# Attention scores and maxima in 32-row tiles of TensorE, one value product per key tile, keys laid out through DRAM

**Profile.** The page is one execution under the profiler, slowest core; times in us unless marked ns, Lnnn a source line. Parts: engine busy times, 40 slices in busy tenths (PEclk is TensorE's granted clock), DMA queues, the critical chain, the costliest instruction groups (busy, mean ns, idle before and its releaser), DMA issues.

```text
span 1016.3 us, 21720 instructions
## 1 busy us (share of the span) xinstructions
PE 911.3 (90%) x7093; PEld 414.3 (41%) x7093; DVE 693.2 (68%) x1427; ACT 629.0 (62%) x1072; POOL 642.8 (63%) x751
## 2 busy tenths in 40 slices
PE   6757779999999999999999999999987888998892
PEld 3644333433433433433433433433334344444451
DVE  4577787787777777777777777776546655556644
ACT  3122128678778778778778778776775556666661
POOL 5777856585586586586586587543235466666664
PEclk9657889999999999999999999999999999999997
DMA  5000430203202202202202204101010111111001
GB/s 133 1 1 1 114 81 2 74 2 74 74 2 73 73 0 73 73 6 67 73 13 60 73 20 115 44 14 31 2 51 1 65 64 64 59 37 64 32 1 33
DMA packets 27063, 46.67 MB, mean 46 GB/s; under 512 B 5394, under 2 KB 15354, under 8 KB 27010
## 3 DMA queue, kind: packets, MB, share of 16 engines
q1 hardware_dynamic: 27010, 46.02, 16.7%
HBM read 26.16 MB, written 0.87 MB: 27 GB/s over the span
## 4 chain that ended last, share of the span: by engine, by line
PE 60%; POOL 12%; issue 11%; DVE 7%; ACT 4%; POOLq 2%; DMA 2%; DVEq 1%; SPq 1%; ACTq 0%
PE PS L1461 16%; PE PS L1428 14%; PE PS L1446 14%; POOL hlo L720 7%; PE PS L1297 4%; PE PS L1299 3%; PE PS L1298 3%; DVE mxs L1183 2%; PE PS L1310 2%; POOL wlo L712 1%; POOL tsm L540 1%; PE PS L1363 1%; DVE xe L1217 1%; DMA cb<-comb 1%; ACT exact L771 1%
## 5 line engine op out<-in xcount | busy, mean ns | idle before, releaser
L1183 DVE TENSOR_REDUCE mxs<-PS 128x1 f32<-128x481 f32 (+3 forms) x624 | 397.5, 654 | 127.2 <-PE PS L1428 98.8
L840 ACT ACTIVATE pr<-PS 128x800 f32<-128x800 f32 (+1 forms) x384 | 320.8, 837 | 144.9 <-PE PS L1446 141.6
L1428 PE MATMUL PS<-khi,qbd 128*128 128x481 f16 (+3 forms) x624 | 234.4, 378 | 10.4 <-DVE mxs L1183 10.1
L1461 PE MATMUL PS<-pr,vs 128*18 128x200 f32 x3072 | 205.9, 340 | 3.7 <-ACT pr L840 3.4
L1446 PE MATMUL PS<-qs,ks 109*128 109x400 f16 (+1 forms) x768 | 195.9, 336 | 0.0
L720 POOL TENSOR_TENSOR hlo<-hh,hhi 128x400 f16<-128x400 f32 x128 | 126.9, 1002 | 95.3 <-ACT hhi L902 95.2
L608 POOL TENSOR_TENSOR xlo<-exact,xhi 128x512 f16<-128x512 f32 (+1 forms) x48 | 52.9, 1103 | 138.5 <-ACT exact L763 138.5
L1231 DVE TENSOR_TENSOR hh<-sg,PS 128x400 f32<-128x400 f32 x128 | 72.4, 567 | 95.0 <-ACT sg L909 87.9
L1428 PEld LDWEIGHTS PS<-khi,qbd 128*128 128x128 f16 (+1 forms) x624 | 60.8, 98 | 123.1 <-issue 62.3
L1461 PEld LDWEIGHTS PS<-pr,vs 128*18 128x18 f32 x3072 | 51.8, 96 | 123.9 <-issue 102.3
L909 ACT ACTIVATE sg<-PS 128x400 f32<-128x400 f32 x128 | 63.8, 498 | 47.1 <-PE PS L1299 47.0
(11 more groups left out here) (215 smaller groups left out, 1573.1 us busy)
## 6 DMA issues: line engine op xcount, KB each, us to landing
ks<-khi SPq DMA_DIRECT2D x128, 90.2 KB, 3.1
ct<-in_ctx SPq DMA_DIRECT2D x16, 704.0 KB
ks<-klo SPq DMA_DIRECT2D x64, 90.2 KB, 2.2
cb<-comb SPq DMA_DIRECT2D x6, 800.0 KB, 4.1
wst<-in_L_ffn_Wg SPq DMA_DIRECT2D x8, 256.0 KB, 2.9
wst<-in_L_ffn_Wu SPq DMA_DIRECT2D x8, 256.0 KB, 3.0
wst<-in_L_ffn_Wd SPq DMA_DIRECT2D x8, 256.0 KB, 3.8
cb<-comb SPq DMA_DIRECT2D x2, 600.0 KB, 5.3
```

Of the source, the lines that this page charges most:

```text
L840: nc.scalar.activation(pr[h][0:w, :, :, :].rearrange("p g h q -> p g (h q)"), score[h][0:w], ACT.Exp, scale=SCALE).then_inc(exp_done, 1)
L1183: nc.vector.reduce_max(mxs[s][0:w, rt, c:c + 1], mxp[unit_slot(s, unit)][0:w, 0:CHW[c]], AXL.X)\
L1428: nc.tensor.matmul(mxp[unit_slot(s, unit)][0:w, 0:CHW[c]], rows, khi[s][:, CHO[c]:CHO[c] + CHW[c]], start=True, stop=True).then_inc(mx_fil ...
L1461: last = nc.tensor.matmul(pvp[32 * c:32 * c + 2 * VW, 2 * N * h:2 * N * (h + 1)], vs[s][:, place:place + 2, :].rearrange("p g i -> p (g i) ...
```

**Starting point.**

| what | before |
|---|---|
| time, median of three | 1023.39 us |
| the profiled execution | span 1016.3 us |
| busy share of the span | TensorE 90%, VectorE 68%, GpSimd 63%, ScalarE 62% |
| score products (L1446) | 768, mean 336 ns |
| maximum products (L1428) | 624, mean 378 ns |
| value products (L1461) | 3072, mean 340 ns, up to four at a time |
| maximum reductions on VectorE (L1183) | 624, mean 654 ns |
| exponentials on ScalarE (L840) | 384, mean 837 ns |
| weight loads for score products from 380 to 540 us | 204, two in a step |
| TensorE busy from 60 to 100 us and from 740 to 1016 us | 21.97 of 40.00 us and 223.64 of 276.00 us |

**Task.**

```python
qn = _layernorm(q, qln_g, qln_b)                 # q: (16, 100, 128)
q_ = qn @ Wq.T
kk = _layernorm(k, kvln_g, kvln_b) @ Wk.T        # k = v = ctx: (16, 1444, 128)
vv = _layernorm(v, kvln_g, kvln_b) @ Wv.T
qh = q_.reshape(b, lq, 16, 8)
kh = kk.reshape(b, lv, 16, 8)
vh = vv.reshape(b, lv, 16, 8)
scores = jnp.einsum('bqhd,bkhd->bhqk', qh, kh) / np.sqrt(8)
attn = jax.nn.softmax(scores, axis=-1)
y = jnp.einsum('bhqk,bkhd->bqhd', attn, vh).reshape(b, lq, 128)
g = jax.nn.sigmoid(qn @ Wg.T + bg)
out = y * g @ Wo.T
```

**Modification.** The scores are now eight products in a step instead of two. Each takes 25 rows (3 x 8 for one head, and one row for the maximum) within a 32-row tile of TensorE, with 100 columns; head 4r+j lies in rows 32j to 32j+24 of plane r, and a step works in two of the four row tiles. The maximum of 32 queries of four heads is a product of 32 rows instead of 128 (the 4 queries of each head that are left over keep a product of 128 rows); their number stays 39. The first of a step's maximum products is issued between the second and the third pair of score products. The value products of both halves of a key tile are issued together, every other step, and four buffers hold the exponentials instead of two. The maxima come into place by a 32x32 transpose on VectorE and two subtractions on GpSimd; a product and its copy ("M0"), four products with a mask and one with a row mask go. Queries and keys reach their rows through DRAM: two stores and twelve loads per batch instead of twelve copies within SBUF. VectorE sets the planes to zero and one at the start, and builds the left-over queries (16 small products) once.

```diff
-                rows = qbd[s][:, :, :].rearrange("p h q -> p (h q)")[:, P * rt:P * rt + w]
-                nc.tensor.matmul(mxp[unit_slot(s, unit)][0:w, 0:CHW[c]], rows, khi[s][:, CHO[c]:CHO[c] + CHW[c]],
-                                 start=True, stop=True).then_inc(mx_filled, 1)
+                keys = slice(CHO[c], CHO[c] + CHW[c])
+                dst = mxp[unit_slot(s, unit)][:, 0:CHW[c]]
+                if tile == RT - 1:
+                    ...
+                else:
+                    r = tile // QT32
+                    part = slice(32 * r, 32 * r + 32)
+                    nc.tensor.matmul(dst, qbd[s][part, tile % QT32, :, :].rearrange("p j i -> p (j i)"), khi[s][part, keys], start=True, stop=True).then_inc(mx_filled, 1)
...
-                for g in range(2):
-                    group = 2 * h + g
-                    last = nc.tensor.matmul(score[h][0:w, g, :], ks[s][:, group, P * kt:P * kt + w],
-                                            qs[s][:, GW * group:GW * group + GW], start=True, stop=True)
+                for r in range(HG):
+                    for g in range(2):
+                        j = 2 * h + g
+                        last = nc.tensor.matmul(score[h][0:w, g, N * r:N * r + N],
+                                                ks[s][32 * j:32 * j + PARTS, r, P * kt:P * kt + w],
+                                                qs[s][32 * j:32 * j + PARTS, r, :], start=True, stop=True)
+                    if r == MAX_AMONG:
+                        among()
                 last.then_inc(scored, 1)
...
-                pe.wait_ge(exp_done, STEPS * n + u + 1)
-                for c in range(HG):
-                    place = kt * H + 2 * (HG * h + c)
+                pe.wait_ge(exp_done, STEPS * n + 2 * kt + 2)
+                for h in range(2):
+                    for c in range(HG):
+                        place = kt * H + 2 * (HG * h + c)
...
-                        wait_past(act, pv_done, STEPS * n + u - 1)
+                        wait_past(act, pv_done, KT * n + u // 2 - 1)
...
-                    for k, part in enumerate((khi, khi, klo)):
-                        for g in range(GR):
-                            sp.dma_start(ks[s][32 * k:32 * k + 32, g, :], part[s][32 * g:32 * g + 32, :])\
-                              .then_inc(ks_in[s], 16)
+                    for i, part in enumerate((khi[s], klo[s])):
+                        sp.dma_start(k_dram[s, i], part[:, :]).then_inc(k_stored, 16)
+                    sp.wait_ge(k_stored, 32 * (n + 1))
+                    for k, i in enumerate((0, 0, 1)):
+                        for j in range(GR):
+                            sp.dma_start(sheets(ks[s], k, j), heads(k_dram[s, i], j)).then_inc(ks_in[s], 16)
...
+            nc.vector.memset(qrows[:, :, :], 0.0)
+            nc.vector.memset(qrest[:, :, :, :], 0.0)
+            nc.vector.memset(mx[:, :, :], 0.0)
+            for s in range(2):
+                last = nc.vector.memset(ks[s][:, :, :], 1.0)
+            last.then_inc(planes_set, 1)
...
-                            nc.vector.reduce_max(mx[:, :], mxs[s][:, :, :], AXL.X).then_inc(max_done, 1)
+                            nc.vector.reduce_max(mx[:, :, 0], mxs[s][:, :, :], AXL.X)
+                            dve.drain()
+                            wait_past(dve, qs_done, n)
+                            nc.vector.transpose(mrow[:, :, :].rearrange("p t i -> p (t i)"),
+                                                mx[:, :, :].rearrange("p t i -> p (t i)")).then_inc(max_done, 1)
...
                     if "C" in has:
-                        score_step(batch, u)
+                        score_step(batch, u, first_unit)
...
-                    if "C" in has and u > 0:
-                        value_step(batch, u - 1)
+                    if "C" in has and u % 2 and u > 1:
+                        value_step(batch, u // 2 - 1)
```

More of the change, by code:

```diff
@@ L141, in decoder_layer @@
     QW = H * N
-    RT = -(-QW // P)
-    LASTR = QW - (RT - 1) * P
+    QT32 = N // 32
+    REST = N - 32 * QT32
+    RT = HG * QT32 + 1
     CH = 3
@@ L147, in decoder_layer @@
     UNITS = RT * CH
-    MROW = 96
-    DEPTH = MROW + RT
+    PARTS = 1 + 3 * DH
+    UNIT = [(tile, c) for cc in range(QT32) for c in range(CH) for tile in (QT32 * r + cc for r in (2, 0, 3, 1))]
+    UNIT += [(RT - 1, c) for c in range(CH)]
     TF = -(-KT // 4)
@@ L163, in decoder_layer @@
     NF = len(fills_of("ABCD"))
-    assert D == P and STEPS == 2 * KT and KC * KCW == S and B % 2 == 0 and GW <= BANK
+    assert D == P and STEPS == 2 * KT and KC * KCW == S and B % 2 == 0 and GW <= BANK and HG * REST <= 32
     def later(batch, k):
@@ L247, in repeat, with heads, sheets @@
         return ap.unsqueeze(1).to_broadcast([n, k, ap.shape[1]])
+    q_dram = nc.dram_tensor("q_dram", (2, P, TOK), F16, kind="Internal").ap()
+    k_dram = nc.dram_tensor("k_dram", (2, 2, P, S), F16, kind="Internal").ap()
+    def heads(part, j):
+        return part.rearrange("(r j d) s -> j d r s", r=HG, d=DH)[j]
+    def sheets(planes, k, j):
+        return planes[32 * j + 1 + DH * k:32 * j + 1 + DH * k + DH, :, :]
     with ExitStack() as ctx:
@@ L307, in decoder_layer @@
         XT = sb("XT", [P, TOK], stack=first)
-        QT = sb("QT", [P, TOK], stack=first)
+        qt_only = ExitStack()
+        QT = sb("QT", [P, TOK], stack=qt_only)
+        qt_only.close()
+        qlo = sb("qlo", [P, 2 * TOK], F16, first)
         KVH = sb("KVH", [N, B, 3 * P], stack=first)
@@ L330, in decoder_layer @@
         klo = [sb(f"klo{i}", [P, S], F16, early) for i in range(2)]
-        qbd = [sb(f"qbd{i}", [P, H, N], F16, early) for i in range(2)]
-        ks = [sb(f"ks{i}", [DEPTH, GR, S], F16, early) for i in range(2)]
+        qbd = [sb(f"qbd{i}", [P, QT32, HG, 32], F16, early) for i in range(2)]
+        ks = [sb(f"ks{i}", [P, HG, S], F16, early) for i in range(2)]
         vs = [sb(f"vs{i}", [P, KT * H, VW], stack=early) for i in range(2)]
-        qs = [sb(f"qs{i}", [DEPTH, RT * P], F16, early) for i in range(2)]
-        pr = [sb(f"pr{i}", [P, 2, HG, N], stack=early) for i in range(2)]
+        qs = [sb(f"qs{i}", [P, HG, N], F16, early) for i in range(2)]
+        pr = [sb(f"pr{i}", [P, 2, HG, N], stack=early) for i in range(4)]
         mxs = [sb(f"mxs{i}", [P, RT, CH], stack=early) for i in range(2)]
-        mx = sb("mx", [P, RT], stack=early)
-        mrow = sb("mrow", [DEPTH, P], F16, early)
+        mx = sb("mx", [P, RT, 32], F16, early)
+        mrow = sb("mrow", [P, RT, 32], F16, early)
         pvs = sb("pvs", [P, GR * N], stack=early)
@@ L368, in decoder_layer @@
         x_in, attn_weights_in, weights_in = sem("x_in"), sem("attn_weights_in"), sem("weights_in")
-        ident_done, consts_done, ct_zeroed, zeros_done, ones_done = (
-            sem(n) for n in ("ident_done", "consts_done", "ct_zeroed", "zeros_done", "ones_done"))
+        ident_done, consts_done, ct_zeroed, zeros_done = (
+            sem(n) for n in ("ident_done", "consts_done", "ct_zeroed", "zeros_done"))
         tok_stats, tok_scale = sem("tok_stats"), sem("tok_scale")
@@ L373, in decoder_layer @@
             sem(n) for n in ("folded", "k_done", "h_scaled", "attn_done", "qn_done"))
-        qhi_done, gate_done, qrows_in = sem("qhi_done"), sem("gate_done"), sem("qrows_in")
+        qhi_done, gate_done, q_stored, qrows_in, k_stored = (
+            sem(n) for n in ("qhi_done", "gate_done", "q_stored", "qrows_in", "k_stored"))
         ctx_in = [sem(f"ctx_in{i}") for i in range(2)]
@@ L378, in decoder_layer @@
         xlo_done, khi_done, klo_done = sem("xlo_done"), sem("khi_done"), sem("klo_done")
+        planes_set, qrest_done = sem("planes_set"), sem("qrest_done")
         qbd_done, qs_done = sem("qbd_done"), sem("qs_done")
-        mx_filled, mx_reduced, max_done, max_stacked = (
-            sem(n) for n in ("mx_filled", "mx_reduced", "max_done", "max_stacked"))
+        mx_filled, mx_reduced, max_done = (sem(n) for n in ("mx_filled", "mx_reduced", "max_done"))
         scored, exp_done, pv_done, pv_copied = (sem(n) for n in ("scored", "exp_done", "pv_done", "pv_copied"))
@@ L459, in _ @@
                 pre.taken(sp, "Q", k)
-            for k, part in enumerate((qhi, qlo, qhi)):
-                for g in range(GR):
-                    sp.dma_start(qrows[32 * k:32 * k + 32, g, :], part[32 * g:32 * g + 32, :]).then_inc(qrows_in, 16)
+            for i, part in enumerate((qhi[:, :], qlo[:, 0:TOK])):
+                sp.dma_start(q_dram[i], part).then_inc(q_stored, 16)
+            sp.wait_ge(planes_set, 1)
+            sp.wait_ge(q_stored, 32)
+            for k, i in enumerate((0, 1, 0)):
+                for j in range(GR):
+                    sp.dma_start(sheets(qrows, k, j), heads(q_dram[i], j)).then_inc(qrows_in, 16)
             def load_expert(pair, s):
@@ L570, in _ @@
             nc.gpsimd.tensor_copy(kvmask[:, P:P + H], kvmask[:, 0:H])
-            for k in range(3):
-                pool.drain()
```

(67 more changed lines are left out.)

71 lines of the change are left out of this document (21 added, 50 removed).

**Outcome.** Run time went up by 10.4%.

The kernel after takes 1132.06 us (median; 1121.08 to 1182.04 in six runs) against 1021.1 us before in the same comparison (1019.04 to 1028.32): a ratio of 1.1041, 95% interval 1.0984 to 1.1098. By the medians it is 111 us slower, and 106 us by the ratio, where 63 us less was forecast. Four of the six runs took 1121 to 1133 us at a mean granted clock of 0.82 to 0.83 and make the ratio; the other two, the profiled one among them (1165.49 us at 0.79), are in the median alone, so the sums of this profile overstate the loss, and its pattern is what is read here.

The account below looks back on a forecast made before the run. The prediction took TensorE to bound the attention phases: 1023 us, less 69 for 4.6 us saved in each of about 15 phases, plus 5 for opening fills and left-over queries, gives about 960 us, range 915 to 1005.

Parts of the forecast that it names:

- TensorE sets the pace of the phases, at full clock: Attention phases before the change: TensorE busy 159.59 of 160 us at full granted clock, VectorE 122.62, ScalarE 120.52.
- The sum of 31.5 us of TensorE a phase: Attention phase after the change: TensorE's need with cheaper scores, values and maxima, against 37.6 us a phase before.
- The row tiles overlap mostly, at 0.3 us a step: Score products: row tiles mostly overlap, 0.3 us a step, so scores fall from 8.4 to about 7 us a phase.
- The strongest way to the other side: Scores: no overlap, weight loads exposed, 0.6 us a step, kernel about 1050 us; slower by over 1% had chance 0.07.
- Eight serial small products would cost 0.48 us: Score step on TensorE: small products follow every 0.06 us, so eight serial make 0.48 us, two at a time 0.24.
- The maximum banks on VectorE will make TensorE wait, and a phase takes 33 us: Attention phases: VectorE's two maximum banks make TensorE wait, so a phase takes 33 us, 4.6 less than before.
- A phase costs what its work costs: Attention phase on TensorE: cost built from scores, values, maxima and fills, with no term for the code.
- Pairing the value steps saves 1.5 us a phase: Value products: half the changes between kinds of product go, about 0.1 us each, so values fall by some 1.5 us.
- The opening costs about 5 us more: Start of the kernel: VectorE's fills and the left-over queries together cost about 5 us.
- Key transfers through DRAM have a phase of slack: Key transfers: moving the keys through DRAM has a phase of slack; no cost was added for it.

**Why the prediction was wrong.**

The main cause of the 111 us is TensorE's clock. With scores and maximum products both over 32 of the array's 128 rows, TensorE was granted half clock, 1.2 GHz, even where it was never idle. The kernel before with nothing but its score and maximum products cut to 32 rows had TensorE busy for 1073.68 of 1076 us at a granted clock of 0.51, and took 1512.36 us instead of about 1021. In the kernel after the clock was granted at 0.75 over the attention phases of its profiled execution, against 1.00 before. With its score and maximum products taken over all 128 rows again, all else as changed, it took 1084.74 us instead of 1132.06 and had 0.97. So the net loss to the row tiles is 47 us, after whatever their overlap gave, and 81 us when TensorE's loop is written out in both kernels (1124.49 against 1043.28 us). The 32-row maximum products are needed for it: with them alone taken over all rows, and the scores left in row tiles, the clock was 0.95 and the kernel took 1112.89 us.

The prediction, point by point:

- *TensorE sets the pace of the phases, at full clock.* Right for the kernel before (159.59 of 160 us busy). The step that failed is that its unit costs, all read at full clock, were carried over to the changed kernel. The sum of 31.5 us of TensorE a phase would have needed 2.4 GHz. The phases of the kernel after took 39.4 to 54.1 us (36.7 and 32.1 for the last two, which hold less), with 8.4 to 46.2 us of each at half clock.
- *The row tiles overlap mostly, at 0.3 us a step.* Right: at full clock twelve score products and two maximum products began within 0.25 us, a step's eight scores took 0.21 us (four pairs, 0.052 us apart), and 0.31 us with the change to a 128-row product. The strongest way to the other side that the prediction gave, tiles that do not overlap and weight loads that show, with a time of 1050 us, did not happen. The direction came out as it feared, by a mechanism it did not name; that its 1050 us lie nearer to the measured time is luck.
- *Eight serial small products would cost 0.48 us.* Too high: taken over 128 rows, one after another, they cost 0.36 us, about as much as the two products of 400 columns (0.35 us). The price had been read from products of 128 columns, and these have 100. The overlap had less to win from them than the prediction thought: 0.15 us a step (0.36 to 0.21), and 0.05 where a 128-row product followed (0.36 to 0.31), instead of 0.18 (0.48 to 0.30).
- *The maximum banks on VectorE will make TensorE wait, and a phase takes 33 us.* The mechanism was right, the size too small. In 160 us of the kernel after, TensorE waited for the reductions for 23.3 us at its weight loads, against 5.6 us before. The shortest full phase took 39.4 us, 8.4 of them at half clock. As half clock can at most double what runs under it, at full clock it would have been 35.2 us or more: at most 2.6 us under the 37.8 of before, not 4.6. Issuing the maximum product behind all scores instead of amid them changed nothing that can be measured (1126.57 us), so the place is not the point.
- *A phase costs what its work costs.* The prediction had no term for the code. TensorE's loop over two phases grew from 696 to 980 products, each with its weight load. At its five jumps back TensorE then stood for 3.8 to 6.1 us, while a packet of instructions came in, and once more for 3.8 us at a packet inside a phase. With the phases written out the stops were gone. That won 41.5 us where the products were over 128 rows (1084.74 to 1043.28 us): 31.5 us of standing, and the half clock that followed every stop for 3.4 to 6.8 us. In the changed kernel itself it won only 7.6 us (1132.06 to 1124.49 us). The two causes don't add up. Why the clock takes back most of what the stops gave was not settled: the written-out kernel still had 0.79 in the phases.
- *Pairing the value steps saves 1.5 us a phase.* Right in size (1.3 us at full clock), and given back to new waits.
- *The opening costs about 5 us more.* Too little. With full-height products the first exponential started 10 to 12 us later than before (166.4 and 168.4 against 156.7 us): VectorE's fills end at 19.8 us, its statistics start 6.0 us late, and the first maximum reduction of the kernel after starts 9.5 us late (120.35 against 110.87 us), 2.25 us of this being the left-over queries. With the row tiles it was 20 us (176.8 us): between 120 and 177 us TensorE had a clock of 0.59, against 0.86 with full-height products, so the first maximum products ran slowly, too.
- *Key transfers through DRAM have a phase of slack.* Nothing speaks against it for the keys themselves: no stop was left when the loop was written out.

In sum, from 1132 down to 1021 us: 47 us go with the row tiles, 41 with the stops once the clock is full (in the other order it is 8 and 81), and 22 remain, of which the profiles show 12 in the opening and 11 in the phases (603.9 against 592.5 us from the first score to the last value product). In the phases of that kernel, with 128-row products and its loop written out, TensorE, at full clock and without stops, still needed 38.9 us a phase, 36.5 of them busy. Before, TensorE was busy for 37.7 of 37.8 us. So the paired value products did win their 1.3 us (16 of them cost 0.81 us there, 12 times a phase, against twice 0.46 before; 1.5 had been forecast), and 2.4 us of idle time took more than that, 1.5 us of it waits for VectorE's reductions. The overlap of the row tiles by itself shows only beside 128-row maximum products: a step's scores and one maximum product took 0.62 us in row tiles and 0.57 us without, at full clock. What it gave where the maximum products were in row tiles as well was not seen by itself; it lies within the net loss of 47 us.

By the Trainium skill, page "TensorE: Matmul & The Clock Gate", section "Part 1: The HAM clock gate", the clock follows how busy TensorE has been of late, and idle is what makes it fall. The trace agrees where the products were over 128 rows and TensorE stopped: the clock was half for 3.4 to 6.8 us at each stop and whole in between. Over 32 rows the measurement differs and decides: an engine that was busy for 1073.68 of 1076 us had 0.51, while one with products over 128 rows and idle for 6% of its attention stretch, in short waits, had 1.00. The Trainium skill, page "Runtime: NRT & Kernel Launch", section "Instruction fetch mechanics", says that a taken branch whose target lies outside the two pages held at the moment makes the engine wait for its instructions. The five stops at the jump back agree. The size of two pages, 256 instructions each by that section, does not: the loop of the kernel before, 696 products and as many weight loads, moved no packet on instruction queue q8, which has 84 packets in the kernel after and 27 before, between 303 and 693 us. The 2048 instructions that the section gives TensorE's memory do fit both: the trace has 1569 instructions of TensorE in the loop before and 2133 in the loop after.

**What to carry to other kernels.**

Before small products are spread over row tiles, ask what that does to TensorE's clock. With scores and maximum products both in 32-row products, full occupancy did not keep the clock here, and what the overlap gave was less than what the clock took; a test that cuts the rows of the existing products, and changes nothing else, shows it in one run. Count the instructions of a loop body when a change multiplies small products: with 980 products and their weight loads every jump back was a stop, with 696 none was, and the instruction packets in the profile tell of it. A stop costs more than it lasts where the clock is half behind it. Unit costs read at one clock hold only if the changed kernel keeps that clock.

**What the hardware showed that was not expected.**

- Half clock at full occupancy: 0.51 granted with TensorE busy for 99.8% of 1076 us, all through 32-row score and maximum products, although the value products and the fills between them used 128 rows. With 32-row scores and 128-row maximum products it was 0.95, and with all over 128 rows 0.97, both with the loop's stops; without the stops, and all over 128 rows, 1.00. With scores in row tiles alone it was 1.00 from 179 to 327 us, ahead of the first stop.
- A loop of 696 products and as many weight loads in TensorE's program was repeated for 390 us without a packet on instruction queue q8; one of 980 moved packets there in every round, and stopped for 3.8 to 6.1 us at the jump.
- Products of 100 columns and 128 rows that load new weights each time follow one another every 0.045 us at full clock (eight in 0.36 us), as fast per column as two of 400 columns (0.35 us): their weight loads are hidden.
- A change from a 128-row to a 32-row product costs about 0.1 us: a maximum product took 0.31 us ahead of 32-row scores and 0.21 us ahead of 128-row ones. A change of the number of weight columns costs as much: in the kernel before it took 0.31 us ahead of scores whose weights have 36 columns (the last key tile), and 0.21 us ahead of those with 128. The Trainium skill, page "TensorEngine Tiling (Array Packing)", section "Key Properties", says that a change of the tiling mode drains TensorE; these rows agree.
